# All projections of a gated-linear-attention block moved into a seven-product first stage, recurrence last in bf16 parts

**Profile.** The page is one execution under the profiler, slowest core; times in us unless marked ns, Lnnn a source line. Parts: engine busy times, 40 slices in busy tenths (PEclk is TensorE's granted clock), DMA queues, the critical chain, the costliest instruction groups (busy, mean ns, idle before and its releaser), DMA issues.

```text
span 3144.1 us, 41628 instructions; the slowest of 8 cores (3118.7 to 3144.1 us)
## 1 busy us (share of the span) xinstructions
PE 2947.6 (94%) x13056; PEld 1365.6 (43%) x13056; DVE 1579.6 (50%) x2260; ACT 924.3 (29%) x2000; POOL 624.5 (20%) x605
## 2 busy tenths in 40 slices
PE   3699999988899999998999999999999999999997
PEld 2344444433344444444444444444444444444443
DVE  7676666646766666623433343344334334433443
ACT  5445455432121212002222222222222222222222
POOL 5534444425554444010000000000000000000000
PEclk8899999987899999999999999999999999999999
DMA  5357877757687888382124314321341233143201
GB/s 159 108 158 186 178 180 174 177 132 212 201 217 217 223 229 237 127 251 81 41 67 114 115 47 128 108 79 49 128 146 29 80 114 109 50 131 108 67 14 54
DMA packets 157666, 410.88 MB, mean 131 GB/s; under 512 B 13216, under 2 KB 64416, under 8 KB 153360
## 3 DMA queue, kind: packets, MB, share of 16 engines
q1 hardware_dynamic: 129936, 312.53, 32.0%
q0 software_dynamic: 27520, 95.71, 14.1%
HBM read 292.64 MB, written 115.34 MB: 130 GB/s over the span
## 4 chain that ended last, share of the span: by engine, by line
PE 73%; DVE 8%; DMA 6%; ACT 5%; issue 4%; POOL 2%; DVEq 0%; ACTq 0%; SPq 0%; POOLq 0%
PE pb L474 6%; PE pb L472 6%; PE pb L473 6%; PE pb L407 5%; PE pb L409 5%; PE pb L410 5%; PE pb L369 4%; PE pb L372 3%; PE pb L374 3%; DMA b_h<-h_d 3%; PE pb L501 3%; PE pb L503 3%; PE pb L502 3%; PE pb L459 3%; PE pb L461 3%
## 5 line engine op out<-in xcount | busy, mean ns | idle before, releaser
L799 DVE RECIPROCAL k_e<-k_e 128x512 f32<-128x512 f32 x64 | 214.6, 3353 | 416.1 <-ACT k_e L896 416.1
L752 DVE TENSOR_TENSOR f_acc<-pb,f_acc 128x512 f32<-128x512 f32 x448 | 303.6, 689 | 226.7 <-PE pb L410 214.9
L369 PE MATMUL pb<-a_xc,a_w1c 128*128 128x512 bf16 x896 | 350.0, 391 | 59.2 <-POOL a_xc L1251 28.9
L407 PE MATMUL pb<-b_w2c,b_h 128*128 128x512 bf16 x896 | 347.3, 388 | 30.7 <-DMA b_h<-h_d 17.7
L372 PE MATMUL pb<-a_xc,a_w1c 128*128 128x512 bf16 x896 | 349.7, 390 | 0.0
L374 PE MATMUL pb<-a_xc,a_w1c 128*128 128x512 bf16 x896 | 349.3, 390 | 0.0
L409 PE MATMUL pb<-b_w2c,b_h 128*128 128x512 bf16 x896 | 347.2, 387 | 0.0
L410 PE MATMUL pb<-b_w2c,b_h 128*128 128x512 bf16 x896 | 347.0, 387 | 0.0
L1438 POOL DMA_DIRECT2D out<-f_acc x16 | 8.5, 532 | 1688.6 <-DVE f_acc L841 1688.6
L873 DVE SCALAR_TENSOR_TENSOR st_S<-st_S,k_alast,pb 128x512 f32<-128x512 f32 x128 | 94.2, 746 | 230.4 <-PE pb L549 225.2
L501 PE MATMUL pb<-w_woh,h_ogh 128*128 128x512 bf16 x512 | 194.0, 379 | 2.8 <-DVE f_acc L841 2.8
(11 more groups left out here) (216 smaller groups left out, 4899.1 us busy)
## 6 DMA issues: line engine op xcount, KB each, us to landing
b_h<-h_d SPq DMA_DIRECT2D x64, 896.0 KB, 8.0
h_d<-a_h SPq DMA_DIRECT2D x32, 1280.0 KB, 7.1
a_w1f<-w_l SPq DMA_DIRECT2D x16, 1024.0 KB, 11.9
h_d<-a_h SPq DMA_DIRECT2D x32, 512.0 KB, 6.8
b_w2f<-w_l SPq DMA_DIRECT2D x16, 1024.0 KB, 15.0
w_wvh<-wv_hi SPq DMA_DIRECT2D x32, 512.0 KB, 9.0
w_wvl<-wv_lo SPq DMA_DIRECT2D x32, 512.0 KB, 10.0
w_wgh<-wg_hi SPq DMA_DIRECT2D x32, 512.0 KB, 10.2
```

The costliest lines, as they stand in the source:

```text
L369: te.matmul(bank[:], W[:, i - 1, 0, k, :], X[:, i - 1, 0, :, k, :], start=(i in (1, 2, 5) and k == 0), stop=False, skip_group_check=True)
L407: te.matmul(bank[:], hh, W[:, i - 1, 0, :], start=(i in (1, 2, 5) and z == 0), stop=False, skip_group_check=True)
L752: v.tensor_tensor(out=acc[j][:, dsl], in0=b_bank(n, i)[:], in1=acc[j][:, dsl], op=ALU.add).then_inc(s_add, 1)
```

**Timings so far.**

| what | value |
|---|---|
| measured, median of 3 | 3156.18 us |
| span of the profiled execution, slowest core | 3144.1 us |
| TensorE busy | 2947.6 us (94%), 13056 instructions |
| weight loads | 1365.6 us (43%), beside the matmuls |
| VectorE busy | 1579.6 us (50%) |
| ScalarE busy | 924.3 us (29%) |
| GpSimd busy | 624.5 us (20%) |
| HBM read, written | 292.64 MB, 115.34 MB |
| chain that ended last | TensorE 73%, VectorE 8%, DMA 6%, ScalarE 5% |

**Reference program.**

```python
def _gla_scan(q, k, v, gk):                      # per batch and head
    def step(S, inp):
        q_t, k_t, v_t, g_t = inp
        S = S * jnp.exp(g_t)[:, None] + k_t[:, None] * v_t[None, :]
        return (S, q_t @ S)
...
# HEADS = 4, D = 1024, q and k 4 x 256 wide, v and g 4 x 512 wide, R = 16
xn = _layernorm(x)
q = split(xn @ Wq, 256) * 256 ** (-0.5); k = split(xn @ Wk, 256); v = split(xn @ Wv, 512)
gk = split(jax.nn.log_sigmoid(xn @ Wgk1 @ Wgk2 + bgk2) / 16.0, 256)
o = _gla_scan(q, k, v, gk)
g = (xn @ Wg).reshape(b, n, 4, 512)
o = o * jax.lax.rsqrt(jnp.mean(o * o, axis=-1, keepdims=True) + 1e-5) * g_norm_weight
attn = (o * (g * jax.nn.sigmoid(g))).reshape(b, n, 2048) @ Wo
ffn = jax.nn.relu(xn @ w1 + b1) @ w2 + b2        # 4096 wide
return x + attn + ffn
```

**Change tried.** The q, k, v and g projections join the FFN's first layer as quads of stage A: 64 "V" quads (256 output columns of v and of g for two chunks, matmuls of 256 columns with the tokens as the stationary operand), then 16 "K" quads (128 columns of q and of k for 1024 tokens), then the 32 FFN quads as before ("F"). Each quad is seven products. The low-rank gate, its scan, SiLU (Exp, Ln, Exp instead of Exp and a reciprocal), the gating of q and k and the turned k are done there as well, for whole quads, and q, k, turned k and v go to HBM as bf16 hi and lo parts with SiLU(g) in float32. Stage B stays, and splits only Wo. The last stage walks chunks outside and heads inside: it loads the stored operands six deep, computes scores, output and state update in three bf16 matmuls each, keeps the state in float32 with bf16 hi and lo copies (lo made by GpSimd), keeps all of Wo in SBUF, and adds up the four heads' products with Wo in PSUM before one addition per chunk.

```diff
+    VQ = [("V", (w, r // JC, r % JC)) for w in range(8) for r in range(8)]
+    KQ = [("K", (k // 4, (k // 2) % 2, k % 2)) for k in range(16)]
+    FQ = [(w, p) for w in range(NW - 2) for p in range(2)]
+    FQ += [(NW - 2, 0), (NW - 1, 0), (NW - 2, 1), (NW - 1, 1)]
+    quads = VQ + KQ + [("F", z) for z in FQ]
...
         def a_product(q, i):
-            w, p = quads[q]
+            kd, z = quads[q]
...
+            if kd == "V":
+                p, jj = z[1:]
+                if q < 8:
+                    x_ready(q, i)
+                X = XC[p]
+                for k in range(4):
+                    s = subs_of(q)[k // 2]
+                    if k % 2 == 0:
+                        te.wait_ge(s_wl, wl_no(s, i))
+                    W = slot(s)
+                    cs = slice(k % 2 * 256, k % 2 * 256 + 256)
+                    xh, xl = X[:, i - 1, 0, jj, k, :], X[:, i - 1, 1, jj, k, :]
+                    te.matmul(out, xh, W[:, i - 1, 0, cs], start=(fresh and k == 0), stop=False,
+                              skip_group_check=True)
+                    te.matmul(out, xh, W[:, i - 1, 1, cs], start=False, stop=False, skip_group_check=True)
+                    last = te.matmul(out, xl, W[:, i - 1, 0, cs], start=False, stop=(k == 3),
+                                     skip_group_check=True)
...
         te.wait_ge(s_ident, 2)
-        for cp in range(JC):
-            turn(cp)
-        for n, (q, i) in enumerate(a_order):
+        turn(0)
+        turn(1)
+        for q, i in a_order:
             a_product(q, i)
-            if n < JC:
-                turn(JC + n)
+            if i == 2 and 2 <= q + 1 < 8:
+                turn(q + 1)
+            if i == 5 and Q0K - 5 <= q < Q0K - 1:
+                p_u(q - (Q0K - 5))
+            if i == 2 and kind(q) == "K":
+                p_z(q)
+            if i == 5 and kind(q - 1) == "K":
+                k_turn(q - 1, 0)
+            if i == 7 and kind(q - 1) == "K":
+                k_turn(q - 1, 1)
...
+        def v_post(q):                      # ScalarE
...
+            act(esg[:], gb[x][:], AF.Exp, scale=-1.0).then_inc(s_ss, 1)
+            sc.wait_ge(s_ss, 3 * q + 1)
+            act(esg[:], esg[:], AF.Ln, bias=1.0).then_inc(s_ss, 1)
+            sc.wait_ge(s_ss, 3 * q + 2)
+            act(esg[:], esg[:], AF.Exp, scale=-1.0).then_inc(s_ss, 1)
+            sc.wait_ge(s_d11, q + 1)
+            sc.wait_ge(s_d12, q + 1)
             if q > 1:
...
+                sc.wait_ge(s_vst[x], 32 * (q // 2))
+            act(vst[x][:, :, 0, :], vb[x][:], AF.Copy).then_inc(s_vh, 1)
...
+        def p_o(i):
+            j, h = i // NH, i % NH
+            bank, x = o_bank(i), i % 2
...
+            te.matmul(bank[:], ph, r_v(i, 0), start=True, stop=False)
+            te.matmul(bank[:], ph, r_v(i, 1), start=False, stop=False)
+            te.wait_ge(s_plo2, i + 1)
+            last = te.matmul(bank[:], pl, r_v(i, 0), start=False, stop=(j == 0))
+            if j > 0:
...
+                for c2 in range(2):
+                    qth, qtl = r_qk(i, 0, c2, 0), r_qk(i, 0, c2, 1)
+                    te.matmul(bank[:], qth, Shi[h][c2][:], start=False, stop=False)
+                    te.matmul(bank[:], qth, Slo[h][c2][:], start=False, stop=False)
+                    last = te.matmul(bank[:], qtl, Shi[h][c2][:], start=False, stop=(c2 == 1))
+            last.then_inc(s_o, 1)
...
-        for i in range(12):
-            fill(0, i)
-        for ui in range(NU):
...
+        scores(0)
+        for i in range(NI):
+            if i + 1 < NI:
+                scores(i + 1)
+            p_o(i)
+            p_kv(i)
+            if i > 0:
+                out_proj(i - 1, 0)
+            og_turn(i)
+            if i > 0:
+                out_proj(i - 1, 1)
```

More of the change, by code:

```diff
@@ new lines, in build_program @@
+    zw = put(144, "q_zw", [128, 1024], BF16)
+    u_r1 = put(146, "q_ur1", [128, 512])
+    maskd = put(146, "q_mask", [128, 512])
+    pg_f = put(126, "q_plf", [128, 1024])
+    wgk1h = put(130, "q_wgk1h", [128, 8, C], BF16)
+    wgk1l = put(132, "q_wgk1l", [128, 8, C], BF16)
+    pg_h = put(134, "q_plh", [128, 2048], BF16)
+    pg_l = put(138, "q_pll", [128, 1024], BF16)
+    kh = put(172.5, "q_kh", [128, 2, 512])
+    Gt = [put(178.5 + 4 * i, f"q_g{i}", [128, 2, 512]) for i in range(2)]
+    Et = [put(186.5 + 4 * i, f"q_e{i}", [128, 2, 512]) for i in range(2)]
@@ L188, in build_program @@
[L188 to L196, removed]
+    woh = [put(kb, f"w_oh{h}", [128, 4, 2, 512], BF16) for h, kb in enumerate((8, 24, 186.5, 148.5))]
@@ L287, in build_program @@
     s_plob = [sem(f"prep_out_b{i}") for i in range(2)]
[L288 removed]
+    s_hld = [sem(f"h_or_chunk_in{i}") for i in range(NR)]
+    hld_b = [16 * (NB // 4)] * 4 + [0] * (NR - 4)
     s_bst, s_mv, s_lnv, s_inv, s_nmi, s_norm, s_tr, s_ev = (sem(x) for x in (
@@ L320, in build_program @@
+    s_plh, s_pll = sem("prep_scaled_hi"), sem("prep_lo")
+    s_sc, s_msk, s_phi, s_plo2, s_o, s_kv = (sem(x) for x in (
+        "scores", "p_masked", "p_hi", "p_lo", "o_bank", "kv_bank"))
+    s_S, s_Sh, s_Sl = sem("state"), sem("state_hi"), sem("state_lo")
+    s_srms, s_og, s_ogT, s_ogh, s_ogl = (sem(x) for x in (
+        "inv_rms_steps", "o_gated", "o_turned", "o_hi", "o_lo"))
     s_w, s_wacc = sem("wo_bank"), sem("wo_added")
-    s_out = [sem(f"out{j}") for j in range(JC)]
+    s_out = [sem(f"row_out_back{j}") for j in range(JC)]
@@ L376, in a_product @@
-            last.then_inc(s_pa, 1)
+            out = a_out(q, i)
+            fresh = i in (1, 2, 5)
+            if kd == "V":
[15 more added lines that the diff above has]
+                                     skip_group_check=True)
+            else:
+                p = z[-1]
+                s = subs_of(q)[0]
+                te.wait_ge(s_wl, wl_no(s, i))
+                W, X = slot(s), XC[p]
+                for k in range(4):
+                    ks = slice(k * 128, k * 128 + 128)
+                    te.matmul(out, W[:, i - 1, 0, ks], X[:, i - 1, 0, :, k, :],
+                              start=(fresh and k == 0), stop=False, skip_group_check=True)
+                    te.matmul(out, W[:, i - 1, 0, ks], X[:, i - 1, 1, :, k, :],
+                              start=False, stop=False, skip_group_check=True)
+                    last = te.matmul(out, W[:, i - 1, 1, ks], X[:, i - 1, 0, :, k, :],
+                                     start=False, stop=(k == 3), skip_group_check=True)
@@ new lines, in a_product, with p_u @@
+            last.then_inc(s_pa, 1)
+        def p_u(t):
+            te.wait_ge(s_gk, 1)
+            te.wait_ge(s_gkd, 1)
+            if t > 1:
+                te.wait_ge(s_ur, t - 1)
+            elif t == 0:
+                te.wait_ge(s_ev, 4 * 8)
+            parts = ((1, 0), (2, 4)) if t % 2 == 0 else ((1, 0), (5, 0), (3, 4))
+            bank, X = z_bank(t % 2), XC[t // 2]
+            for n, (i, k0) in enumerate(parts):
+                for k in range(4):
+                    xh, xl = X[:, i - 1, 0, :, k, :], X[:, i - 1, 1, :, k, :]
+                    te.matmul(bank[:], wgk1h[:, k0 + k, :], xh, start=(n == 0 and k == 0), stop=False)
+                    te.matmul(bank[:], wgk1h[:, k0 + k, :], xl, start=False, stop=False)
+                    last = te.matmul(bank[:], wgk1l[:, k0 + k, :], xh, start=False,
+                                     stop=(n == len(parts) - 1 and k == 3))
+            last.then_inc(s_u, 1)
@@ new lines, in p_z @@
+        def p_z(q):
+            k = q - Q0K
+            d8, p = k // 2, k % 2
+            if k == 0:
+                te.wait_ge(s_ud, NT)
+                te.wait_ge(s_ua, 3 * NT)
+                te.wait_ge(s_zwd, 96)
+            for e in range(2):
+                if k > 0:
+                    te.wait_ge(s_ze, 2 * (k - 1) + e + 1)
+                te.matmul(z_bank(e)[:], zw[:, d8 * 128:(d8 + 1) * 128], u_bf[2 * p + e][:],
+                          start=True, stop=True).then_inc(s_z, 1)
@@ L378, in b_product, with k_turn @@
+        def k_turn(q, e):
+            k = q - Q0K
+            te.wait_ge(s_kh, 2 * k + e + 1)
+            if 2 * k + e > 0:
+                te.wait_ge(s_khl, 2 * k + e)
+            elif k == 0:
+                te.wait_ge(s_ev, 4 * 8)
+            for j in range(JC):
+                last = te.transpose(kT_bank[:, j * C:(j + 1) * C], kh[:, 1 - e, j * C:(j + 1) * C], ident[:])
+            last.then_inc(s_kT, 1)
         def b_product(n, i):
@@ new lines, in p_kv @@
+        def p_kv(i):
+            if i >= NI - NH:
+                return
+            for c2 in range(2):
+                if i > 0:
+                    te.wait_ge(s_S, 2 * (i - 1) + c2 + 1)
+                khh, khl = r_qk(i, 2, c2, 0), r_qk(i, 2, c2, 1)
+                te.matmul(kv_bank(c2)[:], khh, r_v(i, 0), start=True, stop=False)
+                te.matmul(kv_bank(c2)[:], khh, r_v(i, 1), start=False, stop=False)
+                te.matmul(kv_bank(c2)[:], khl, r_v(i, 0), start=False, stop=True).then_inc(s_kv, 1)
```

(275 more changed lines are left out.)

1587 lines of the change are left out of this document (686 added, 901 removed).

**Effect.** The edit saved 6.6% of the run time.

The kernel takes 2944.89 us (median of 4 runs) against 3157.55 us before, a ratio of 0.934 (95% interval 0.929 to 0.938). The profiled execution spans 2939.7 us, where that of before spans 3144.1 us. One of the four runs was in a slower state of the chip (3125.69 us), and the three others took 2939.35, 2941.27 and 2948.52 us, so differences to the median of 2944.89 us are uncertain by some 4 us.

A forecast was written before the change was run, and what follows sets the result against it. TensorE was taken to bound the part changed, though the first stage runs below its rate. Start 40, projection quads 985, FFN 1280 and last stage 600 sum to 2905 us; some 10 us more gave 2910 us, range 2810 to 3050.

The forecast's parts named there:

- Last stage: Stage after the FFN: TensorE works 9.1 us per pair of head and chunk, about 600 us with 3% of waits.
- vector and scalar work fits beneath: Last stage: a pair's vector and scalar work, under 5 us each, fits beneath TensorE's 9.1 us.
- Short matmuls: v and g quads: 84 matmuls of 256 columns still cost by their columns, 9.0 us a quad, 578 us for 64.
- The strongest way to slower: Projection quads: late evictions make v and g quads 14 us, q and k quads 24; 3210 us; chance of slower 0.07.
- The term that failed: Projection quads in the first stage: 578 us for v and g plus 310 for q and k, 985 us at 90%.
- one efficiency, 90%: All 80 projection quads: they run at 90% of TensorE's rate, taking 985 us.
- the tight engine: q and k quads: VectorE is tightest beside TensorE, its bf16 casts already taking 1117 ns under GpSimd traffic.
- The term that hid the miss: FFN products: they keep their 1280 us, with the old kernel's third stage counted from 1440 us on.

**Why the prediction was right, and which of its terms were not.**

The forecast was 2910 us, 2810 to 3050; the kernel takes 2944.89 us, a ratio of 0.934 to the 3157.55 us before. The direction, the range and the last stage were right. Two terms of the sum missed by 108 and 62 us in opposite directions; that the total came within 35 us is partly luck.

**Main cause of the gain.** Two savings on TensorE make most of it. Each was put back alone. With the recurrence's products in float32 again (and values that are not the reference's) the kernel took 3027.58 us, 83 us more, of which 73 us are in the last stage itself. With an eighth product in each projection quad it took 3056.47 us, 112 us more. With the side work put back that had left the FFN quads it took 2964.34 us, 19 us more. These come to 214 us, near the whole difference of 213, but that is a coincidence and no account. The third stage also lost some 48 us of idle time on TensorE (1770.0 us for 1714.8 busy before, 587.1 for 580.0 after), the start got 27 us shorter and the first FFN quad 44, while stalls in the new quads cost 58 us at their start and 108 us in the q and k quads.

**Last stage: right.** The prediction put a pair of head and chunk at 9.1 us of TensorE's work, 600 us in all with waits. It runs at 9.19 us a pair, 587 us in all, with clock 1.00 and no gap in the middle. The reason given, that vector and scalar work fits beneath, holds: in these 587 us VectorE is busy for 230 and ScalarE for 203. By the order of the program, with the chunk loop outside, four heads that don't depend on each other follow one another, and a pair's norm, gate and turn lie beneath its neighbour's product with Wo. That this order is what hides them is argued; no run swapped the loops back.

**Short matmuls: right.** The prediction assumed that a 256-column matmul costs by its columns. They start 0.11 us apart, and a v and g quad takes 9.17 us against 9.0 worked out. The strongest way to slower was that evictions, in ScalarE's order behind other work, come too late, so that a v and g quad takes 14 us and a q and k quad 24. In the v and g quads it did not come about beyond the first eight, which take 16.4 us each while x is still being prepared (58 us more than at the later rate). In the q and k quads it did, at 26.2 us each, and the late copy does stand in ScalarE's order.

**The term that failed: the projection quads, 985 us predicted, 1093 us measured.** The step was to give all 80 quads one efficiency, 90%, read from the FFN quads. Neither kind of quad ran at it. Of the miss, 32 us are in the v and g quads (674 instead of 642): their start took 58 us and the low-rank product, which the sum had left out, 26, while the quads after the start, at 9.17 us instead of the 10 that 90% gives, won some of it back. The larger part, 74 us, is in the 16 q and k quads: 419 us instead of 345, or 26.2 us each where TensorE has 19.4 us of work. The prediction named VectorE as the tight engine there. It is busy for only 243 of 419 us. The cause is an order. The copy that empties the bank of the first turned k tile stands in ScalarE's queue behind exponentials that wait for VectorE's scan, so TensorE waits 4.7 us on average for that bank, in 15 of the 16 quads, and then runs the next matmuls at 0.43 instead of 0.216 us. With only that order changed the kernel took 2877.72 us, 67 us faster, the quads took 21.9 us each, and the granted clock rose from 0.89 to 0.98. Of the 68.5 us that these quads won, some 42 were idle time of TensorE and some 26 matmuls that had run at half the clock behind the waits.

The Trainium skill, "TensorE: Matmul & The Clock Gate", section "What's actually happening", states that the engine's default is half rate and that activity releases it. Here the matmuls right after a wait of 4.23 us start 0.43 us apart, where those ahead of it start 0.22 us apart, so the trace agrees.

**The term that hid the miss: the FFN's products, 1280 us predicted, 1218 us measured.** The third stage was taken to begin at 1440 us, which is where a window had been cut; by the lines of its matmuls it begins at 1374 us. The other end was cut wrong as well: the term counts from 160 us (1440 - 160 = 1280), and the FFN's first product starts at 68 us. So the term held 66 us of the third stage's first projections and lacked 92 us of the FFN, which took 1306 us in truth. From there the FFN got 88 us shorter, which the prediction had put at nothing: 44 us are its first quad's wait for x, about 13 the side work that left, some 9 a spell of lower clock (0.81) on the profiled core of before, 6 are in stage B, and some 16 stay open. A window's edge is not a stage's edge: first and last start of each line give it.

**The projections by themselves did not gain.** With the low-rank product they took 1022 us of TensorE's time between the recurrence's products, and take 1093 us as quads of their own, although they have an eighth fewer columns (worth 112 us). The stall of the q and k quads and the slow first eight quads cost more than the eighth saved. Without the 68.5 us of the stall that the changed order gave back they would take about 1025 us, as much as before. By this account the gain shows in what is left behind: the third stage without its projections went from 748 to 587 us.

**What to carry to other kernels.**

A wait of 4 us per quad on the engine that bounds the kernel is worth more than its length, because the clock falls with it (42 us of idle time less gave 68.5 us); look for it in the waits of that engine by stretch, then ask what stands ahead of the late copy in its engine's program. Moving that copy ahead of work that waits for something slower cost nothing and gave 67 us. When float32 products bound a stage, three bf16 products of split parts are cheaper (3.57 against 4.74 us a pair of head and chunk), provided that the split can be done off the critical path.

**What was not expected of the hardware.**

Two scans of 128x512 on VectorE take 2.33 us in one quad and 4.43 us in the next of the same kind:

```profile
986.69 4.43 DVE L795 TENSOR_TENSOR_SCAN q_g<-q_mask,q_g 128x512 f32<-128x512 f32 x2
1014.80 2.33 DVE L795 TENSOR_TENSOR_SCAN q_g<-q_mask,q_g 128x512 f32<-128x512 f32 x2
```

In the slow case that starts at 1038.60 us, GpSimd's weight sums run at the same time, and the second is drawn out as well (L1444, 2.18 us). In the fast case at 1014.80 us GpSimd's last instruction, the first row here, is over:

```profile
1013.17 1.16 POOL L1466 TENSOR_TENSOR q_kst<-a_b,q_kst 128x512 bf16<-128x512 f32 x1
...
1038.50 1.32 POOL L1443 TENSOR_TENSOR a_ws<-a_w1f 128x512 f32<-128x512 f32 x1 [2.49 <-DMA a_w1f<-wqk_l]
...
1039.77 2.18 POOL L1444 TENSOR_TENSOR a_w1f<-a_w1f 128x512 f32<-128x512 f32 x1
```

The Trainium skill, "SBUF — State Buffer", section "SBUF: two separate sides", says that VectorE and GpSimd share a pair of ports, and that when a VectorE instruction has two SBUF inputs and a GpSimd instruction reads SBUF, the one that starts first holds it for its whole length. The rows fit that. So do all 32 scans of this core: the 19 beside which GpSimd runs for at most 0.24 us take 1.19 to 1.22 us, and the 13 beside which it runs for more than 1.1 us take 2.22 to 2.32 us. No run here takes GpSimd's work away, so the cause is not shown by an experiment.
